# Attention in groups of 16 tiles: two value visits a group in place of four, and the coarse products dealt anew

### What does this kernel compute?

```python
ctx = X @ We.T
influence = jnp.einsum('bqe,bke->bqk', ctx, ctx)
Q, K, V = (heads(Wq), heads(Wk), heads(Wv))          # 16 heads of width 16
scores = jnp.einsum('bhqd,bhkd->bhqk', Q, K) * SCALE + 0.1 * influence[:, None]
attn = jax.nn.softmax(scores, axis=-1)
out = jnp.einsum('bhqk,bhkd->bhqd', attn, V)
```

### Which lines change?

Instead of one visit after each of the four segments there are two after the first and two after the third, none after the second and fourth. Each place has both key tiles of a chain. The segments have seven, six, seven and six waves as before; each has still four coarse products, in other waves.

```diff
-SEGMENTS = [("CfffffC", "fCffffC"), ("CfCfff", "fffCfC"), ("CfffffC", "CfffffC"), ("CffffC", "fCfCff")]
+SEGMENTS = [("fffCffC", "fCffffC"), ("CffffC", "CCffff"), ("fffCffC", "fCffffC"), ("CffffC", "CCffff")]
+VISITS_AFTER = [(0, 1), (), (2, 3), ()]
...
-        for which in range(VISITS):
+        for now in range(VISITS):
             for slot, r, segment in ENDED_IN_SEGMENT:
                 before = slot in GROUP_BEFORE
-                if segment == which and (group > 0 if before else group < NG * STEPS):
+                if segment == now and (group > 0 if before else group < NG * STEPS):
                     home[group - before, slot, r] = free.popleft()
-            if group > 0:
+            for which in VISITS_AFTER[now] if group > 0 else ():
                 chain, r = chain_of_visit(which)
...
-                        for which, waves in enumerate(GROUP_SEGMENTS):
+                        for now, waves in enumerate(GROUP_SEGMENTS):
...
-                            if g > 0:
-                                times_v(s, g - 1, which)
-                            elif s > 0:
-                                times_v(s - 1, NG - 1, which)
-                            else:
-                                for _ in range(PER_PAIR):
-                                    for r, bank in ((0, fine[1][:, 0, :]), (1, fine[1][:, 1, :])) if which < 2 else ((1, o_ps[:, :]),):
-                                        idle_product(r, bank)
+                            for which in VISITS_AFTER[now]:
+                                if g > 0:
+                                    times_v(s, g - 1, which)
+                                elif s > 0:
+                                    times_v(s - 1, NG - 1, which)
+                                else:
+                                    for _ in range(PER_PAIR):
+                                        for r, bank in ((0, fine[1][:, 0, :]), (1, fine[1][:, 1, :])) if which < 2 else ((1, o_ps[:, :]),):
+                                            idle_product(r, bank)
```

### Where does the old version spend its time?

How to read it: one execution, slowest core, us unless ns; L and a number is a source line. 1 busy time by engine, 2 the same in 40 slices (tenths; PEclk the granted TensorE clock), 3 DMA queues, 4 the chain that set the end, 5 groups by cost and what they waited for, 6 DMA issues and landing times. The chain is left out here.

```text
span 3584.5 us, 72182 instructions
## 1 busy us (share of the span) xinstructions
PE 3506.4 (98%) x25779; PEld 2033.9 (57%) x25779; DVE 3155.0 (88%) x5134; ACT 2526.0 (70%) x4719; POOL 563.6 (16%) x383
## 2 busy tenths in 40 slices
PE   5999999999999999999999999999999999999999
PEld 4998765555555455555554555555545555544898
DVE  7996899999999899999999999999999999970898
ACT  4664247777777777777777777777777777777565
POOL 5992100000000000000000000000000000001697
PEclk9999999999999999999999999999999999999999
DMA  3003811111112211111121111111211111111100
GB/s 139 18 20 119 202 25 28 28 28 30 28 34 49 48 28 28 28 28 28 34 51 46 28 28 28 28 28 34 60 37 29 41 43 41 28 19 36 41 19 22
DMA packets 285076, 148.69 MB, mean 41 GB/s; under 512 B 184624, under 2 KB 236240, under 8 KB 284240
## 3 DMA queue, kind: packets, MB, share of 16 engines
q1 hardware_dynamic: 279904, 140.38, 16.3%
q10 hardware_dynamic: 4848, 4.10, 0.4%
HBM read 106.79 MB, written 32.51 MB: 39 GB/s over the span
## 5 line engine op out<-in xcount | busy, mean ns | idle before, releaser
L1658 DVE TENSOR_REDUCE tops<-coarse 128x1 f32<-128x512 f32 x3952 | 2504.6, 684 | 210.0 <-PE coarse L1442 108.9
L1598 ACT ACTIVATE x_all<-fine 128x512 f32<-128x512 f32 x4096 | 2117.5, 603 | 742.9 <-PE fine L1467 741.5
L1486 PE MATMUL o_ps<-x_all,values 128*17 128x512 f32 x8192 | 1078.2, 598 | 0.2 <-ACT x_all L1598 0.2
L1467 PE MATMUL fine<-slots,key_low 49*128 49x512 f32 x3072 | 770.5, 392 | 0.0
L1467 PE MATMUL fine<-more_slots,key_low 49*128 49x512 f32 x2560 | 724.6, 414 | 0.2
L1442 PE MATMUL coarse<-key_b,slots 48*128 48x512 f32 (+1 forms) x2022 | 669.8, 432 | 4.8 <-DVE tops L1658 4.8
L1442 PE MATMUL coarse<-key_a,slots 48*128 48x512 f32 (+1 forms) x2016 | 665.6, 432 | 2.1 <-PEq L908 1.1
L1442 PEld LDWEIGHTS coarse<-key_b,slots 48*128 48x128 f32 (+1 forms) x2022 | 287.6, 185 | 460.3 <-DVE tops L1658 376.6
L1442 PEld LDWEIGHTS coarse<-key_a,slots 48*128 48x128 f32 (+1 forms) x2016 | 286.4, 185 | 449.8 <-DVE tops L1658 337.7
L1467 PEld LDWEIGHTS fine<-slots,key_low 49*128 49x128 f32 x3072 | 384.6, 185 | 61.0
L1467 PE MATMUL fine<-area,key_low 49*128 49x512 f32 x1536 | 415.1, 412 | 0.7 <-ACT x_all L1598 0.2
(11 more groups left out here) (234 smaller groups left out, 3211.2 us busy)
## 6 DMA issues: line engine op xcount, KB each, us to landing
slots<-scratch_c_query SPq DMA_DIRECT2D x256, 64.0 KB, 2.1
slots<-scratch_q SPq DMA_DIRECT2D x448, 32.0 KB, 1.9
slots<-scratch_q SPq DMA_DIRECT2D x192, 64.0 KB, 2.0
slots<-neg_max SPq DMA_DIRECT2D x768, 0.5 KB, 2.0
more_slots<-scratch_c_query SPq DMA_DIRECT2D x62, 128.0 KB, 2.7
more_slots<-scratch_c_query SPq DMA_DIRECT2D x124, 64.0 KB, 2.5
key_low<-scratch_k SPq DMA_DIRECT2D x96, 64.0 KB, 2.0
x_all<-in_L_attn_X SPq DMA_DIRECT2D x4, 1024.0 KB, 12.4
```

The source lines that it names most:

```text
L1467: return pe.matmul(fine[slot // HEADS][:, r, :], keys, query, start=what == "direct", stop=what == "new", skip_group_check=slot % HEADS > 0)
L1486: last = pe.matmul(o_ps[32 * head:32 * head + DK + 1, :], v_all[:, head_of(s, head), kt, :], tile_of(group, HEADS * chain + head, r)[0], s ...
L1598: act.activation(tile, fine[slot // HEADS][:, r, :], ACT.Exp).then_inc(probs_ready, 1)
L1658: dve.tensor_reduce(tops[t % 2][:, head * QT + q, idx % KB:idx % KB + 1], coarse_bank(t, idx), AX.X, ALU.max).then_inc(tops_ready, 1)
```

### How fast was the old version?

| what | value |
|---|---|
| time, median of 3 runs | 3590.88 us (3587.39 to 3591.69) |
| the profiled execution | 3586.3 us, span 3584.5 us |
| TensorE matmul busy | 3506.4 us (98%) |
| TensorE weight loads | 2033.9 us (57%), over the matmuls |
| VectorE busy | 3155.0 us (88%) |
| ScalarE busy | 2526.0 us (70%) |
| GpSimd busy | 563.6 us (16%) |
| maxima of coarse products (L1658) | 3952, busy 2504.6 us, idle ahead of them 210.0 us |
| exponentials (L1598) | 4096, busy 2117.5 us, idle ahead of them 742.9 us |
| value products (L1486) | 8192 records, busy 1078.2 us |
| granted TensorE clock, mean | 0.994 |

### What was predicted before the run?

TensorE was taken to set the pace before, VectorE after: 0.6 to 0.75 us more per half group, 512 times, adds 310 to 385 us, with TensorE's saving lost. Forecast 3932 us, range 3865 to 3985 us.

### Did it help?

New time over old: 1.0765, so slower.

The changed kernel takes 3865.80 us, median of 4 runs (3865.61 to 3865.93), the kernel before 3591.19 us beside it (3587.39 to 3591.69). The ratio is 1.0765, 95% interval 1.0752 to 1.0778: 275 us slower. The granted TensorE clock is 0.996 in the profiled execution, as good as before (0.994).

What follows compares the result with a forecast made beforehand.

Steps and rivals of the forecast that it cites:

- VectorE runs dry at each pair of visits, and the kernel becomes slower: In attention, VectorE idles 0.8 to 1.0 us at each pair, adding 310 to 385 us; slower given chance 0.92.
- TensorE sets the pace before, it is never idle: In attention before the change, TensorE is never idle and sets the 11.04 us per group of 16 tiles, 256 times.
- Maxima run 0.66 us apart: On VectorE in attention, eight maxima take 5.30 us, so 16 need 10.5 us of a group's 11.04.
- The pace is now VectorE's: After the change, eight maxima plus idle time make 6.1 to 6.3 us per half group against 5.52; TensorE's saving vanishes.
- A pair saves TensorE about 0.3 us: Two visits back to back hold TensorE 1.84 us, two single ones 0.98 us each; saving 0.66 us a group.
- The coarse products' chain: 0.54 us from product to maximum, 2.17 us from the last product to the first behind the pair: Around each pair, VectorE restarts at 2.71 us, with at most three maxima, 1.98 us, left from its three banks.
- The 0.1 to 0.25 us from the end of a maximum to the product that it releases: In the three-bank coarse ring, an estimated delay before the released product, subtracted from the 1.98 us of maxima left.

### Why was the prediction right in direction and short in its mechanism?

The main cause of the measured outcome: the two visits of a pair hold TensorE for 1.84 us in one piece. Meanwhile both engines that empty PSUM behind it run dry, VectorE (maxima of coarse products, three banks) for 0.97 to 1.17 us and ScalarE (exponentials of the fine scores, one bank for each half of a chain) for 1.9 to 2.1 us. TensorE must then wait for both over the 13 waves to the next pair. With every maximum and every exponential taken over 256 of its 512 columns, the changed kernel fell from 3865.8 to 3549.3 us, and its loss against the kernel before treated in the same way shrank from 275 to 34 us (the kernel before gained 74 us by it). Either one alone gave back only 20 us (maxima) or 81 us (exponentials), since the other loop is almost as long.

Point by point:

- "VectorE runs dry at each pair of visits, and the kernel becomes slower": right. 3932 us was forecast, 3865.8 us measured, 0.8 us inside the lower end of the stated range of 3865 to 3985 us. With the visits paired and the old order of the coarse products, the kernel took 3857.1 us; with single visits in the new order, 3669.2 us. So the pairs are the cause, not the new deal of coarse products.
- "TensorE sets the pace before, it is never idle": nearly. Its records leave no gap, but they leave none in the slower kernel either. The kernel before became faster by 0.29 us a group (11.05 to 10.76 us) and by 74 us in all when maxima and exponentials were halved, so short waits were already in it: 1170 of its 3762 coarse weight loads between 600 and 3200 us start right where a maximum has ended (0.06 us behind it), and with both halved 6 of 3768 do.
- "Maxima run 0.66 us apart": mis-sized. The trace draws neighbours as one row, and the row of eight held gaps of about 0.12 us which the row does not tell. Here are three maxima of the kernel before and three of the kernel after, on the timeline of VectorE:

```profile
1701.56 2.10 DVE L1658 TENSOR_REDUCE tops<-coarse 128x1 f32<-128x512 f32 x3 [0.23 <-PE coarse L1442]
```

```profile
1708.09 1.88 DVE L1660 TENSOR_REDUCE tops<-coarse 128x1 f32<-128x512 f32 x3
```

  With 1.88 us for three and a duration of 0.68 us for one, they start 0.60 us apart when VectorE is never kept waiting. Eight take 4.9 us, not 5.3 us. VectorE was therefore less close to its limit before (9.6 us of 11.04, not 10.5). Eight maxima of 4.9 us and the measured idle time of 0.97 to 1.17 us make 5.9 to 6.1 us for a half, against the 6.1 to 6.3 us stated.
- "The pace is now VectorE's": this is the step that failed. VectorE sets the pace of neither half of a group by itself. In one half, 5.98 us, the loop over the coarse banks and the loop over the exponentials end together: it took 5.93 us with the maxima halved and 5.94 us with the exponentials halved. The other half, 6.14 us, is paced by the exponentials: the first starts 1.05 us after the pair, four take 2.07 us, and the first product of the next tile chain needs the bank of the fourth. With the maxima halved, this half stayed at 6.15 us, and the kernel was only 20 us faster. The prediction did not look at ScalarE, 70% busy before, nor at the banks that it empties. In the kernel before, a visit lay between two segments and covered the exponentials of the tiles ahead of it. The change takes away every second such cover.
- "A pair saves TensorE about 0.3 us": neither shown nor refuted as a time. The pair itself measured 1.84 us, as forecast. But in no run did a half group with a pair come out shorter: with both consumers halved it took 5.45 us, against 5.41 us with two single visits, and a weight load there still sat idle for 0.27 us until an exponential was done. Whether the 0.3 us would appear with the exponentials hidden altogether was not tried.
- "The coarse products' chain: 0.54 us from product to maximum, 2.17 us from the last product to the first behind the pair": measured 0.53 us, and 0.33 + 1.84 us where no half lags. The 0.1 to 0.25 us from the end of a maximum to the product that it releases came out at their low end: 0.06 us to its weight load (1708.07 to 1708.13) and some 0.1 us to the product. VectorE's idle time at a pair was 0.97 to 1.17 us, against 0.8 to 1.0 us stated.

So two errors had opposite signs: the maxima were priced too high, and the exponentials' loop was left out. With the exponentials halved, which leaves VectorE's loop alone, the kernel took 3784.8 us, 80 us below the stated range; the loop that was left out added 81 us. That the time landed in the range is luck.

A visit has a price beyond its own products, which is what the change was meant to save. Timeline of TensorE in the kernel before, behind a visit that starts at 1702.86, 0.33 us after the last product, and ends at 1703.84:

```profile
1704.18 0.40 PE L1442 MATMUL coarse<-key_b,slots 64*128 64x512 f32 x1
1704.41 0.62 PE L1467 MATMUL fine<-more_slots,key_low 49*128 49x512 f32 x3
1704.65 0.39 PE L1442 MATMUL coarse<-key_b,slots 64*128 64x512 f32 x1
```

It is 0.34 us from the first wave behind the visit to the second, where waves follow each other every 0.23 us otherwise. At these two places products on 64 rows in two halves and products on 128 rows in groups of 17 columns follow each other. The Trainium skill, "TensorEngine Tiling (Array Packing)", section "Key Properties", states that a change of tiling mode drains TensorE. These rows agree with it, though no run here separates the change of mode from the visit.

The Trainium skill, "TensorEngine Tiling (Array Packing)", section "PSUM Bottleneck", says that after a fourfold speedup of TensorE by tiling, copying out of PSUM may become the bottleneck. No run here changes the tiling; what they show is that the two engines that empty PSUM can set the pace of a kernel whose TensorE counts as busy for 98%.

### What carries over to other kernels?

Going in and out of a block of work often can be worth its price on a busy engine, if the work around the block is what feeds the others: here four interruptions of 0.98 us cost less than two of 1.84 us. Before merging work into a longer block, compare its length with what each consumer has in its buffers at that moment, and do so for every ring that hangs on the engine, not only for the busiest consumer. Two loops of nearly one length hide each other: shortening either gave 20 or 81 us, both together 317 us (74 us of which the kernel before gained too).

### What was unexpected in the hardware?

- Maxima of 128x512 from PSUM show a duration of 0.68 us each but start 0.60 us apart when nothing holds them (three in 1.88 us); exponentials of 128x512 show about 0.60 us and eight of them end within 4.07 us. The mean duration of a record is no measure of throughput; the length of a run without gaps is.
- The product records stay seamless while TensorE waits. It counts as busy for 98% of the span in a kernel that is 275 us slower; the fine products that wait for an exponential are drawn into rows like one of 0.99 us for three. The idle time ahead of the weight loads tells it, with one exception: the 0.85 us ahead of the first load behind a visit stand there in every kernel, as the visit's own time.
- A weight load that waited starts 0.05 to 0.06 us after the maximum or exponential that releases it has ended. By this distance even waits too short to be marked can be found.
